# Shares of the experts spread by a gather of DRAM rows in place of matrix products

**Profiler page.** One profiled execution on the slowest core, in us unless ns is written; L12 is line 12 of the kernel. 1 busy time (PEld: TensorE's weight loads), 2 busy tenths in 40 slices (PEclk: granted clock), 3 DMA queues, 4 the chain that ended last, 5 costly groups with the idle time before them and its releaser, 6 DMA issues. The chain is left out here.

```text
span 861.2 us, 15630 instructions
## 1 busy us (share of the span) xinstructions
PE 765.8 (89%) x5228; PEld 658.2 (76%) x5228; DVE 550.9 (64%) x1288; ACT 378.0 (44%) x808; POOL 372.5 (43%) x373
## 2 busy tenths in 40 slices
PE   5899999999999999999798669990898976999996
PEld 3679889999999898999798427670486855888885
DVE  4577777777777777774675767748527744544444
ACT  4556656666666666656442122320623242222221
POOL 1576777777777777774000022102201321545331
PEclk9999999999999999999999769996797966999999
DMA  8100000000000000000201729932001001211201
GB/s 313 55 11 11 10 9 9 9 9 9 8 1 9 9 9 9 2 1 1 81 26 45 225 75 282 288 117 94 1 1 68 1 1 38 53 54 43 61 9 49
DMA packets 23705, 45.32 MB, mean 53 GB/s; under 512 B 4208, under 2 KB 15856, under 8 KB 23024
## 3 DMA queue, kind: packets, MB, share of 16 engines
q1 hardware_dynamic: 22896, 42.68, 15.5%
q0 software_dynamic: 768, 2.10, 0.9%
HBM read 42.67 MB, written 2.10 MB: 52 GB/s over the span
## 5 line engine op out<-in xcount | busy, mean ns | idle before, releaser
L604 PE MATMUL o_ps<-wv_t,ckv 128*128 128x128 f32 x1152 | 152.3, 277 | 4.8 <-DVE outT L660 4.8
L604 PEld LDWEIGHTS o_ps<-wv_t,ckv 128*128 128x128 f32 x1152 | 138.5, 192 | 11.1 <-issue 10.5
L748 POOL TENSOR_SCALAR wide<-wide,rinv 128x128 f32<-128x128 f32 (+7 forms) x128 | 96.1, 751 | 100.2 <-DVE rinv L645 99.9
L705 ACT ACTIVATE wide<-s_ps,nmax 128x128 f32<-128x128 f32 (+7 forms) x128 | 95.0, 742 | 50.4 <-DVE nmax L652 50.0
L652 DVE CUSTOM_DVE_ANT_0 s_ps<-s_ps,mask_w 128x128 f32<-128x128 f32 (+7 forms) x128 | 96.8, 756 | 12.9 <-PE s_ps L581 10.2
L729 POOL TENSOR_TENSOR ckvT<-tok_T 128x512 f32<-128x512 f32 x64 | 82.6, 1291 | 9.2 <-DVE tok_T L633 9.2
L594 PE MATMUL t_ps<-ident,wide 128*128 128x128 f32 x576 | 83.9, 273 | 1.8 <-POOL wide L748 1.7
L739 POOL TENSOR_TENSOR qk_lo<-ckvT,qk_hi 128x512 fp32r<-128x512 f32 x64 | 82.1, 1285 | 6.6 <-ACT qk_hi L671 6.6
L692 ACT ACTIVATE wv_t<-t_ps 128x512 f32<-128x512 f32 (+3 forms) x128 | 66.0, 515 | 39.3 <-PE t_ps L594 37.9
L594 PEld LDWEIGHTS t_ps<-ident,wide 128*128 128x128 f32 x576 | 69.2, 140 | 12.6 <-POOL wide L748 3.1
L581 PE MATMUL s_ps<-qk_hi 128*128 128x256 f32 (+2 forms) x192 | 76.2, 397 | 1.2 <-ACT wo L710 0.7
(11 more groups left out here) (329 smaller groups left out, 1882.1 us busy)
## 6 DMA issues: line engine op xcount, KB each, us to landing
e_up<-in_w_up SPq DMA_DIRECT2D x16, 768.0 KB, 5.4
e_dn<-in_w_dn SPq DMA_DIRECT2D x16, 384.0 KB, 6.4
wu<-in_w_up SPq DMA_DIRECT2D x14, 320.0 KB, 3.0
w_qk<-in_wq_split SPq DMA_DIRECT2D x16, 128.0 KB, 2.2
wo<-in_wo_p SPq DMA_DIRECT2D x1, 2048.0 KB, 13.1
wd<-in_w_dn SPq DMA_DIRECT2D x14, 128.0 KB, 2.1
outT<-in_L_wmod SPq DMA_DIRECT2D x3, 512.0 KB, 6.1
wide<-in_wmod_p SPq DMA_DIRECT2D x1, 1536.0 KB, 6.2
```

The lines of the kernel that those rows point to most:

```text
L604: mm = pe.matmul(o_ps[:, 0:P], ckv[:, kb, :], probsT[tv % 2][:, kb, :], start=(kb == 0), stop=(kb == tv))
L705: act.activation(out, view, ACT.Exp, bias=nmax[:, i % 4:i % 4 + 1], scale=-1.0, accum_out=rowsum[:, i % 4:i % 4 + 1]).then_inc(exp_done, 1)
L748: pool.tensor_scalar(p, p, rinv[:, t1 % 4:t1 % 4 + 1], 1.0, ALU.mult, ALU.mult).then_inc(norm_done, 1)
```

**Old kernel.**

| what | value |
|---|---|
| time, median of 3 runs | 863.77 us (863.72 to 866.86) |
| the profiled execution's own time | 862.98 us |
| its span in the profile | 861.2 us, 15630 instructions |
| TensorE products (PE) | 765.8 us, 89% of the span |
| VectorE (DVE) | 550.9 us, 64% |
| ScalarE (ACT) | 378.0 us, 44% |
| GpSimd (POOL) | 372.5 us, 43% |
| wd<-in_w_dn, 128 KB load, issue to landing | 2.1 us |
| wu<-in_w_up, 320 KB load, issue to landing | 3.0 us |
| e_up<-in_w_up, 768 KB load, issue to landing | 5.4 us |
| e_slots_x gather on GpSimd (layer 0) | 16 issues, mean 1022 ns |

**Reference program.**

```python
def swiglu_mlp(x, wg, wd):
    y = x @ wg.T
    gate, proj = jnp.split(y, 2, axis=-1)
    return jax.nn.silu(gate) * proj @ wd.T
scores = jax.nn.softmax(flat @ gate_w.T, axis=-1)            # flat: (1024, 256), 8 experts
topk_w, topk_idx = jax.lax.top_k(scores, 2)
topk_w = topk_w / (topk_w.sum(axis=-1, keepdims=True) + 1e-20)
combine = jnp.zeros((T, E), dtype=flat.dtype).at[jnp.arange(T)[:, None], topk_idx].set(topk_w)
for e in range(8):                                            # 176 hidden units each
    y = y + combine[:, e:e + 1] * swiglu_mlp(flat, expert_wg[e], expert_wd[e])
y = y + swiglu_mlp(x, shared_wg, shared_wd)                   # 352 hidden units
```

**Modification.** The program keeps the turned shares of the 9 rows (8 experts and a row of ones) in a tensor in DRAM, which the routing stage now stores before it ends. For each chunk from the third on, GpSimd issues an indirect DMA that fetches for each of the chunk's 128 hidden units the 1,024 shares of its expert (128 rows of 4 KB), into one of two buffers in SBUF. The shared expert's units come first now, so the first two chunks have no expert's units in them; the buffers are filled with ones for these. VectorE multiplies with this buffer in place of the share products' PSUM bank, and the share products, the high and low parts of the shares and the columns that picked an expert for them (128 of 640 of a chunk's up weights) are gone. PSUM banks are given out as two for each half of the tokens; the loops over chunks are written out in place of a loop on the device. In layer 0, the first selection of a step is placed behind the step's up products on TensorE, and its comparison behind the product of silu and linear on VectorE.

```diff
--- before.py
+++ after.py
@@ -36,7 +36,7 @@
 NE1 = E1 + 1
 NC1 = -(-(E1 * I1 + SI1) // P)
-WU1 = 2 * KD * P + P
+WU1 = 2 * KD * P
 def wait_pos(eng, sem, count):
@@ -1129,12 +1129,12 @@
                         pe.wait_ge(w_ready[b % 4], 32 * (b // 4 + 1))
                         pe.wait_ge(turn_copied, b + AHEAD)
                         wait_pos(pe, glu_done, b)
-                        select(b, 0)
                         for k in range(KD):
                             for e in range(EPB):
                                 mm = pe.matmul(up_ps[e * C0:(e + 1) * C0, 0:2 * F0], rows_x[b % 2][:, k, e * C0:(e + 1) * C0],
                                                w_up[b % 4][:, e, k, :], start=(k == 0), stop=(k == KD - 1), skip_group_check=True)
                         mm.then_inc(up_ready, 1)
+                        select(b, 0)
                     if turns(b):
                         wait_pos(pe, turn_copied, b + AHEAD)
@@ -1237,11 +1237,10 @@
                 build_onehot(0)
                 for b in STEPS:
                     if real(b):
-                        map_back(b, 0)
-
                         dve.wait_ge(sil_done, b + 1)
                         wait_pos(dve, turned, b + AHEAD)
                         dve.tensor_tensor(glu[b % 2][:], sil[b % 2][:], up_ps[:, F0:2 * F0], ALU.mult).then_inc(glu_done, 1)
+                        map_back(b, 0)
                     if real(b + AHEAD + 1):
                         build_onehot(b + AHEAD + 1)
                     if real(b - 2):
@@ -1548,14 +1547,30 @@
                     weights.split_up(pool, b, b)
-def route1(nc, loaded, rw, hT, combT_hi, combT_lo, h_hi, h_lo, ident):
+class Shares1:
+
+
+
+    def __init__(self, nc, sb):
+        self.rows = nc.dram_tensor("share_rows", (NE1, T), F32).ap()
+        self.unit_row = sb("unit_row", [P, NC1], mybir.dt.uint32)
+        self.spread = [sb(f"shares{i}", [P, T]) for i in range(2)]
+        self.spread_done = [nc.alloc_semaphore(f"s1_spread{i}") for i in range(2)]
+        self.rows_loaded, self.stored, self.ones = (nc.alloc_semaphore("s1_" + n) for n in ("rows_loaded", "stored", "ones"))
+
+    def gather(self, pool, c):
+        pool.indirect_dma_start(self.spread[c % 2][:], None, self.rows[:, :],
+                                bass.IndirectOffsetOnAxis(ap=self.unit_row[:, c:c + 1], axis=0)).then_inc(self.spread_done[c % 2], 16)
+
+
+def route1(nc, loaded, rw, hT, shares, h_hi, h_lo, ident):
     with ExitStack() as ctx:
         def sb(name, shape, dt=F32):
             return ctx.enter_context(nc.sbuf_tensor(name, shape, dt))
-        comb = sb("comb", [P, NT, NE1])
+        comb, combT = sb("comb", [P, NT, NE1]), sb("combT", [NE1, T])
         one_t = sb("one_t", [P, E1])
         nmax, total, inv, best2, above_n, wsum = (sb(f"r1_{n}", [P, NT]) for n in ("nmax", "total", "inv", "second", "above_n", "wsum"))
         shifted, prob, above, equal, rank, ok, wts = (sb(f"r1_{n}", [P, NT, E1]) for n in
@@ -1593,13 +1607,18 @@
                 act.activation(prob[:], shifted[:], ACT.Exp).then_inc(exp_done, 1)
                 for j in range(2):
                     act.wait_ge(comb_turned, j + 1)
-                    act.wait_ge(comb_zeroed, 2)
-                    act.activation(combT_hi[0:NE1, j * 512:(j + 1) * 512], turn_ps[j][0:NE1, :], ACT.Copy).then_inc(comb_hi, 1)
+                    act.activation(combT[:, j * 512:(j + 1) * 512], turn_ps[j][0:NE1, :], ACT.Copy).then_inc(comb_copied, 1)
+
+            @block.sync
+            def _(sp):
+                sp.wait_ge(comb_copied, 2)
+                sp.dma_start(shares.rows, combT[:]).then_inc(shares.stored, 16)
+                sp.wait_ge(shares.stored, 16)
             @block.gpsimd
             def _(pool):
-                pool.memset(combT_hi[:].bitcast(F32), 0.0).then_inc(comb_zeroed, 1)
-                pool.memset(combT_lo[:].bitcast(F32), 0.0).then_inc(comb_zeroed, 1)
+                for b in range(2):
+                    pool.memset(shares.spread[b][:], 1.0).then_inc(shares.ones, 1)
                 pool.wait_ge(split_done, 1)
                 pool.tensor_tensor(h_lo[:], hT[:], h_hi[:], ALU.subtract).then_inc(split_done, 1)
@@ -1641,10 +1660,6 @@
                 after(dve.tensor_scalar(wsum[:], wsum[:], 1e-20, None, ALU.add))
                 after(dve.reciprocal(inv[:], wsum[:]))
                 dve.tensor_tensor(comb[:, :, 0:E1], wts[:], wide(inv[:]), ALU.mult).then_inc(comb_done, 1)
-                for j in range(2):
-                    dve.wait_ge(comb_hi, j + 1)
-                    cols = slice(j * 512, (j + 1) * 512)
-                    dve.tensor_tensor(combT_lo[0:NE1, cols], turn_ps[j][0:NE1, :], combT_hi[0:NE1, cols], ALU.subtract).then_inc(comb_lo, 1)
 class ExpertWeights1:
@@ -1696,23 +1711,19 @@
         part = sb("e1_part", [P, NT // 2, 2, D])
         ring = [ctx.enter_context(nc.psum_tensor(f"up1_ps{i}", [P, W], F32)) for i in range(4)]
         sum_ps = ctx.enter_context(nc.psum_tensor("e1_sum_ps", [P, NT // 2, 2, D], F32))
-        dn_hi, gate_ready, lin_ready, wt_ready, sil_done, glu_done, act_done, hi_done, lo_done, dn_done, gated, added = (
-            sem(n) for n in ("dn_hi", "gate_ready", "lin_ready", "wt_ready", "sil_done", "glu_done", "act_done", "hi_done",
+        dn_hi, gate_ready, lin_ready, sil_done, glu_done, act_done, hi_done, lo_done, dn_done, gated, added = (
+            sem(n) for n in ("dn_hi", "gate_ready", "lin_ready", "sil_done", "glu_done", "act_done", "hi_done",
                              "lo_done", "dn_done", "gated", "added"))
         pool_steps, stored, added_late = sem("pool_steps"), sem("stored"), sem("added_late")
-        def bank(b, q, item):
-
-            return ring[(3 * (UNITS * b + q) + item) % 4]
+        def bank(q, item):
+
+            return ring[2 * q + item]
         def steps(eng, step):
-            step(0, 0)
-            step(1, 1)
-            with eng.Fori(1, NC1 // 2) as pair:
-                for b in range(2):
-                    step(2 * pair + b, b)
-            step(NC1, 0)
+            for c in range(NC1 + 1):
+                step(c, c % 2)
         def real(c):
             return not isinstance(c, int) or 0 <= c < NC1
@@ -1721,9 +1732,8 @@
             @block.sync
             def _(sp):
-                with sp.Fori(1, NC1 // 2) as pair:
-                    for b in range(2):
-                        weights.load(sp, 2 * pair + b, b)
+                for c in range(2, NC1):
+                    weights.load(sp, c, c % 2)
                 rows = out.rearrange("o (n p) d -> p (o n) d", p=P)
                 for q in (0, 2, 1, 3):
@@ -1738,9 +1748,13 @@
                     if real(c) and not (isinstance(c, int) and c < 2):
                         pool.wait_ge(w_ready[b], 16 * c - 16 * b + 32)
-                        wait_pos(pool, wt_ready, UNITS * (c - 1))
+                        wait_pos(pool, lin_ready, UNITS * (c - 1))
                         pool.sem_inc(pool_steps, 1)
                         weights.split_up(pool, c, b)
+                        pool.wait_ge(shares.rows_loaded, 16)
+                        pool.wait_ge(act_done, UNITS * (c - 1))
+                        pool.sem_inc(pool_steps, 1)
+                        shares.gather(pool, c)
                     if real(c - 1):
                         if not isinstance(c, int) or c > 2:
@@ -1772,15 +1786,10 @@
                             toks = slice(q * W, (q + 1) * W)
                             unit = UNITS * c + q
-                            wait_pos(pe, act_done, unit - 1)
-                            product(bank(b, q, 0), b, 0, toks).then_inc(gate_ready, 1)
-                            wait_pos(pe, sil_done, unit)
-                            product(bank(b, q, 1), b, 1, toks).then_inc(lin_ready, 1)
-
-                            wait_pos(pe, glu_done, unit)
-                            for n, w in enumerate((combT_hi, combT_lo)):
-                                mm = pe.matmul(bank(b, q, 2)[:], wu_hi[b][:, 4 * P:5 * P], w[:, toks], start=(n == 0), stop=(n == 1))
-                            mm.then_inc(wt_ready, 1)
+                            wait_pos(pe, sil_done, unit - 1)
+                            product(bank(q, 0), b, 0, toks).then_inc(gate_ready, 1)
+                            wait_pos(pe, glu_done, unit - 1)
+                            product(bank(q, 1), b, 1, toks).then_inc(lin_ready, 1)
                     if real(c - 1):
                         first, last = isinstance(c, int) and c == 1, isinstance(c, int) and c == NC1
                         pe.wait_ge(dn_split, c)
@@ -1826,17 +1835,17 @@
                             dve.wait_ge(sil_done, n + 1)
                             dve.wait_ge(lin_ready, n + 1)
                             wait_pos(dve, act_done, n - 1)
-                            dve.tensor_tensor(glu[q % 2][:], sil[q % 2][:], bank(b, q, 1)[:], ALU.mult).then_inc(glu_done, 1)
```

(32 more changed lines are left out.)

**Forecast.** The prediction took TensorE to bound layer 1's experts, and summed 863.8 - 12.6 (share products) + 1.7 (store) - 1.0 (layer 0's order) = 851.9 us, range 848.5 to 855.5.

**Effect.** New time over old: 0.985, so faster.

The kernel takes 851.84 us (median of 4 runs, 850.89 to 853.08), against 865.32 us for the kernel before in the same comparison (863.72 to 866.98). The ratio is 0.985, with a 95% interval of 0.983 to 0.987: 1.5% faster, 13.5 us by the medians; the interval allows 11.2 to 14.7 us. The forecast was 851.9 us.

What follows compares the result with a forecast made beforehand.

Steps and rivals of the forecast that it cites:

- two share products cost 0.45 us, and 28 pairs 12.6 us: Layer 1's experts: removing two share products from each of 28 units saves 0.45 us a pair, 12.6 us in all.
- the store makes the routing stage end about 1.7 us later: End of routing stage: storing nine share rows takes an estimated 2 to 2.5 us, ending the stage about 1.7 us later.
- the products that stay keep their price: Layer 1's experts: matmul time that leaves comes off the end almost one for one, 12.6 us for 28 pairs.
- the gathers land ahead of their use: Layer 1's chunks: 512 KB gathers issued a chunk early land in time; GpSimd's work is about 5 us a chunk.
- the strongest way to no gain: Late gathers cost 12 chunks about 1 us each, layer 0 loses 2 us: about 867 us; slower given 0.03.
- writing out the loops costs nothing: Layer 1's loops over chunks: writing them out should cost nothing.
- the new order in layer 0 wins 1 us of the 3.9 us of waits: Layer 0's experts: selections wait 3.9 us for VectorE's comparison; placing the first behind the up products gains 1 us.
- the later comparison delays VectorE's next work: Layer 0's experts: the comparison, placed later, holds up VectorE's next work, 0.75 us a piece.

**Why the prediction was right, and which terms were off.**

The kernel became 13.5 us faster by the medians (865.32 to 851.84 us) because 56 share products left a stage that TensorE bounds. Before, TensorE was busy for all of the 40 us from 760 to 800 us, and it still is. What shows it is the change with two products of the same size put into each unit again, the gathers kept: it took 863.75 us, 1.0003 of the time before (0.9988 to 1.0018).

- **That two share products cost 0.45 us, and 28 pairs 12.6 us.** The price is right: a pair takes 0.45 us in the chain of waits. With two products put back into each unit a chunk takes 9.28 us where the change takes 8.37, 12.7 us over 14 chunks. Pricing by the distance of starts (0.227 us) and not by the record's 0.39 us was what made it right; by the records the 56 products would be 22 us. But the stage did not shrink by all of it. A chunk went from 9.20 to 8.37 us, 0.83 and not 0.91, because the 24 down products went from 2.83 to 2.89 us and the 24 up products from 5.47 to 5.49. Net 11.6 us over 14 chunks, 1.0 us less than forecast. The step that failed is that the products that stay keep their price.
- **That the store makes the routing stage end about 1.7 us later.** It ends 1.2 us later (17.56 us in place of 16.35 from the high-part copy to the first product). The term was sized 0.5 us too high. The prediction put 2 to 2.5 us for the store on top of the last copy, which by its own rows (copy done before 720.48, old end at 721.16) makes at most 1.3 to 1.8 us, and took a value near the upper end. In the trace, from the store's issue to the experts' first product 2.22 us passed, the change of stage included. With the wait for the store moved to GpSimd the stretch takes 16.15 us.
- **That the gathers land ahead of their use.** Right. GpSimd was busy 21.01 us of 40 (4.4 us a chunk; about 5 were forecast). A gather lands 4.6 us after its issue in the median, 5.9 at most, and is used 8.0 to 11.1 us after it. Without gathers at all the kernel took 852.97 us, not less than the 851.84 with them. So the strongest way to no gain, a wait of 1 us in each of 12 chunks, did not come.
- **That writing out the loops costs nothing.** Right: the kernel before with only the loops written out took 864.11 us, 1.0002 of its time (0.9977 to 1.0028).
- **That the new order in layer 0 wins 1 us of the 3.9 us of waits.** The direction is right by the traces; the size is not settled. The stretch of layer 0's experts takes 84.1, 84.8 and 86.0 us in three traces with the old order, and 81.1 to 83.5 us in five with the new one: 2.9 us between the means. The 3.9 us are three waits of TensorE, of 1.29, 1.07 and 1.55 us, at 504, 509 and 515 us: in the first steps, whose weights are already loaded and which have no sums or only the first ones, and not in the full steps, in whose middle the prediction saw TensorE busy for 28.85 of 30 us. The first five steps gained 3 to 5 us; the later eleven gave about 1 us back, in part by waiting for weights. Part of the 3 to 5 us is TensorE's clock. It rose from 0.5 to 1.0 of full speed 13.6 to 20.5 us after the first turn of gathered tokens with the old order and 6.6 to 7.8 us after it with the new one, and no run separates the two. By total times the new order alone gives 1.3 us (0.9988, 0.9973 to 1.0003), and leaving it out of the change costs 0.5 us (852.37 for 851.84): both near the 1 us of the forecast, and neither clear of the noise. That the later comparison delays VectorE's next work cost nothing that shows.

With 2.9 us for layer 0 the terms give 11.6 - 1.2 + 2.9 = 13.3 us, with the 1.3 us of the totals 11.7. The interval of the measured gain, 11.2 to 14.7 us, holds both. The forecast's 12.6 - 1.7 + 1.0 = 11.9 us is near them since its errors stand against each other: 1.0 us too much for the products, 0.5 too much for the store, and between 0.3 and 1.9 too little for layer 0. That 851.9 met 851.84 is luck besides: the forecast started from a median of 863.77 us and the comparison's own is 865.32. Two later comparisons, with 19 and 13 runs of the kernel before, give it 864.13 and 863.87 us.

Why the remaining products became slower by 0.08 us a chunk stays open. A chunk takes the same 8.37 us without the gathers, and with the tile of row numbers padded by 8 bytes, which moves the tiles behind it; and it stays at 9.20 us when only the loops are written out. The new assignment of PSUM banks and the narrower weight tiles were not tried.

**What to carry to other kernels.**

In a stage where TensorE is busy without a gap, work that only copies or spreads data by products is worth the distance between its starts, and a DMA that is issued a chunk ahead can take it over at no cost that shows here: check that it lands before its use (5.9 us at most against 8.0 at least) and that GpSimd's own work fits in the chunk (4.4 of 8.37 us). A wait that a row sums over a loop has to be placed in time before it is priced: here it lay in the first steps, where it came off, and the full steps then waited longer for their weights. A forecast that hits the total can still be off in its terms, so compare stretch by stretch, over several traces, and look at the granted clock of each stretch: here unchanged code scattered by 3.8 us, and a rise of the clock at another moment can look like a gain of the change.

**What the runs showed of the hardware.**

VectorE's multiply with the shares got slower in some places once both of its operands lay in SBUF. With the shares in PSUM it took 673 to 689 ns in all 28 cases:

```profile
L1839 DVE TENSOR_TENSOR e_act<-e_glu,up_ps x28: 673/682/689, 727.8 to 848.4; 128x512 f32<-128x512 f32 x28
```

Reading the shares from SBUF it takes 678 to 1785 ns. The seven over 700 ns all begin while GpSimd is at work on the next weights or on a gather; the two over 1.7 us begin during its subtraction of the 512 columns of up weights. The timeline of the kernel without gathers, in which 12 of the 28 are that long:

```profile
762.13 1.68 POOL L1690 TENSOR_TENSOR wu_lo<-wu,wu_hi 128x512 fp32r<-128x512 f32 x1
762.57 1.78 DVE L1846 TENSOR_TENSOR e_act<-e_glu,shares 128x512 f32<-128x512 f32 x1
```

The multiply ends at 764.35, 0.54 us after GpSimd's instruction. The multiply into `glu`, with one operand in PSUM, takes 0.68 to 0.69 us everywhere. The Trainium skill, SBUF — State Buffer, section "SBUF: two separate sides", says that VectorE and GpSimd share one pair of ports as an exclusive lock, which an operation of VectorE with two SBUF inputs needs against a GpSimd operation that reads SBUF, and that the loser blocks for the whole instruction. These rows agree: the VectorE operation began 0.44 us into GpSimd's and ended 0.54 us after it, as if it had waited for that end. It cost nothing that shows here, since TensorE sets the time of a chunk and VectorE was busy 23.36 of 40 us (19.21 before). No run here shows the price where VectorE sets the time.

A gather of 128 rows of 4 KB landed 4.6 us after its issue in the median, and its issue kept GpSimd for 1.2 us. The Trainium skill, DMA: Bandwidth & Descriptors, section "Anatomy of one DMA — SWDGE (gpsimd) path", fits a transfer that GpSimd issues as 2.0 us plus the bytes over 436 GB/s. An estimate by it is 3.2 us for 512 KB, and the measured time, which decides, is 1.4 us longer.

TensorE starts layer 1's experts at a granted clock of 0.5, that is 1.2 GHz, after the routing's short products with gaps between them, and rises to 2.4 GHz some microseconds into the dense stage. The first 48 up products took 13.91 us in the change's trace, and 13.39, 13.48 and 12.52 in three other kernels with the same products. The clock rose 5.9 us after the first of them in the first of these traces and 3.0 us after it in the one with 12.52: the moment of the rise alone moves a run by up to 1.4 us.
